# Prologue reordered, u's parts written into their slots, and drives read token by token, in a selective scan with a mixture of experts

## The edit

- `u_part` and the three-copy `u_slots_of` are gone. ACT casts u and its rest straight into slots 0 and 3, DVE or POOL writes the last part to slots 6 and 7; for half 0 DVE copies slots 0 and 3 to their two neighbours, for half 1 ACT's casts write three slots each.
- The 16 masks of the first span, 13 on DVE and 3 on POOL before, are all on DVE, in two halves of the blocks: the first ahead of scan 0, the second between scan 0 and scan 1.
- ACT computes the softplus's Abs and Exp ahead of the first cast of the projection; PE projects delta ahead of B and C. x's second half is loaded ahead of the constants, and its statistics come before the first half's normalisation.
- The second half's projections move from ahead of drive 0 to step 2; the first casts of B's rows, the turned x of half 1 and the casts of u's rows move into the loop of decays.
- A drive matmul reads `b_spread` as it lies (token, then 8 neighbouring states) and writes it through the strided order of the bank; before, it read it state by state with a stride over tokens and wrote runs of 16 tokens. The bank's layout is the same.
- The twelve matmuls on `u_rows` in steps 24 to 35 are gone, and those on zeros are 18 where 27 were.

```diff
-WARM = (5, 5, 5, 8, 4)
-WARM_FROM, WARM_UNTIL = 24, 36
-DVE_MASKS = 13
+WARM = (5, 1, 4, 2, 6)
...
 def u_hi(h):
-    nc.scalar.copy(u_part[:, 0, toks(h)], u[:, toks(h)])
+    many = (MID - HI) if h else 1
+    nc.scalar.copy(u_slots[:, :, HI:HI + many, :], repeated(blocks_of(u, h), many))
...
 def show_drive(i):
-    if WARM_FROM <= i < WARM_UNTIL:
-        nc.tensor.matmul(drive[i % 2][:, :], ident_bf[:, :], u_rows[...], ...)
-    to = drive[i % 2][:, :].rearrange("p (n q t) -> p q n t", n=GROUP, q=CBLOCKS)
+    to = drive[i % 2][:, :].rearrange("p (n q t) -> p q t n", n=GROUP, q=CBLOCKS)
     for n in range(CBLOCKS):
         q = w * CBLOCKS + n
         last = nc.tensor.matmul(to[:, n, :, :], u_rows[:, h * HBLOCKS + q, :],
-                                b_spread[k][:, :, q, first:first + GROUP].rearrange("p t n -> p n t"),
-                                start=True, stop=True)
+                                b_spread[k][:, :, q, first:first + GROUP], start=True, stop=True)
...
 # PE
 turn_zn(0)
+project_dt(0)
 project(0)
-project_dt(0)
...
-project(1)
-project_dt(1)
 keep_warm(WARM[4])
 show_drive(0)
...
+    if i == PROJECT_AT:          # 2
+        project_dt(1)
+        project(1)
...
 # DVE
+soft_positive(0)
 cb_rest_of(0)
+step_sizes(0)
 cb_lo(0)
-soft_positive(0)
+u_rest_of(0)
 b_slots_of(0)
-step_sizes(0)
-u_rest_of(0)
 u_lo(0)
-u_slots_of(0)
-mask_first_span()
+u_repeat(HI, MID)
+u_repeat(MID, LO)
+mask_first_span(0, 0, BLOCK)
 scan(0)
+mask_first_span(1, 0, BLOCK)
 for i in range(1, LAST):
...
-    if i == U_SLOTS_AT:
-        u_slots_of(1)
...
+FIRST_B_ROWS_AFTER, TURN_XN_AFTER, PROJECT_AT = (2, 7), 8, 2
```

More of the change, by code:

```diff
@@ L93 @@
 SLOTS = P // BLOCK
+HI, MID, LO = 0, 3, 6
 HBLOCKS = HTOK // BLOCK
@@ L213, in sandwich_kernel @@
         u_rest = soft_pos
-        u_part = sb("u_part", [P, PARTS, TOK], BF16)
         hidden = sb("hidden", [P, HIDDEN_RING, P])
@@ L321, in sandwich_kernel @@
         b_slots_ready = sem("b_slots_ready")
-        u_slots_ready = sem("u_slots_ready")
         u_turned = sem("u_turned")
@@ L325, in sandwich_kernel @@
         spread_masked = sem("spread_masked")
-        spread_masked_pool = sem("spread_masked_pool")
+        u_copied = sem("u_copied")
         z_turned = sem("z_turned")
@@ L386, in toks, with blocks_of, repeated @@
             return slice(h * HTOK, (h + 1) * HTOK)
+        def blocks_of(tile, h):
+            return tile[:, toks(h)].rearrange("p (q t) -> p q t", t=BLOCK)
+        def repeated(part, many):
+            return part.rearrange("p q (a t) -> p q a t", a=1).to_broadcast([P, HBLOCKS, many, BLOCK])
         def tiles(h):
@@ L398, in _ @@
             sp.dma_start(x_in[:, 0:HTILES, :], x_dram[:, 0:HTILES, :]).then_inc(x_loaded[0], 16)
+            sp.dma_start(x_in[:, HTILES:, :], x_dram[:, HTILES:, :]).then_inc(x_loaded[1], 16)
             sp.dma_start(early[:, :], early_in).then_inc(early_loaded, 16)
@@ L401, in _ @@
             sp.dma_start(late[:, :], late_in).then_inc(late_loaded, 16)
-            sp.dma_start(x_in[:, HTILES:, :], x_dram[:, HTILES:, :]).then_inc(x_loaded[1], 16)
             def c_rows_of(h):
@@ L475, in _ @@
             power_in(1)
[L476 to L482, removed]
             def normalise_z(j):
@@ L508, in u_rest_of @@
                 pool.wait_ge(u_hi_ready, 2)
-                nc.gpsimd.tensor_tensor(u_rest[:, later], u[:, later], u_part[:, 0, later], ALU.subtract).then_inc(u_rest_ready, 1)
+                nc.gpsimd.tensor_tensor(blocks_of(u_rest, 1), blocks_of(u, 1), u_slots[:, :, HI, :], ALU.subtract).then_inc(u_rest_ready, 1)
             def u_lo():
                 pool.wait_ge(u_mid_ready, 2)
-                nc.gpsimd.tensor_tensor(u_part[:, 2, later], u_rest[:, later], u_part[:, 1, later], ALU.subtract).then_inc(u_lo_ready, 1)
+                nc.gpsimd.tensor_tensor(u_slots[:, :, LO:, :], repeated(blocks_of(u_rest, 1), SLOTS - LO),
+                                        repeated(u_slots[:, :, MID, :], SLOTS - LO), ALU.subtract).then_inc(u_lo_ready, 1)
             def gate_exp(j):
@@ L570, in cb_mid, with soft_exp @@
                 nc.scalar.copy(cb_part[:, 1, toks(h)], cb_rest[:, toks(h)]).then_inc(cb_mid_ready, 1)
-            def soft(h):
+            def soft_exp(h):
                 part = soft_abs[:, toks(h)]
@@ L578, in soft, with soft_log @@
                 nc.scalar.activation(part, part, ACT.Exp, scale=-1.0).then_inc(soft_exp_ready, 1)
+            def soft_log(h):
+                part = soft_abs[:, toks(h)]
                 act.wait_ge(soft_exp_ready, h + 1)
@@ L583, in u_hi @@
                 act.wait_ge(u_ready, h + 1)
-                nc.scalar.copy(u_part[:, 0, toks(h)], u[:, toks(h)]).then_inc(u_hi_ready, 1)
+                wait_for(act, u_turned, HCHUNKS * h)
+                many = (MID - HI) if h else 1
+                nc.scalar.copy(u_slots[:, :, HI:HI + many, :], repeated(blocks_of(u, h), many)).then_inc(u_hi_ready, 1)
             def u_mid(h):
                 act.wait_ge(u_rest_ready, h + 1)
-                nc.scalar.copy(u_part[:, 1, toks(h)], u_rest[:, toks(h)]).then_inc(u_mid_ready, 1)
+                many = (LO - MID) if h else 1
+                nc.scalar.copy(u_slots[:, :, MID:MID + many, :], repeated(blocks_of(u_rest, h), many)).then_inc(u_mid_ready, 1)
             def b_rows(h, k):
@@ L624, in _ @@
             turn_xn(0)
+            soft_exp(0)
             cb_hi(0)
+            soft_log(0)
             act.wait_ge(late_loaded, 16)
@@ L628, in _ @@
             cb_mid(0)
-            soft(0)
-            turn_xn(1)
             act.wait_ge(a_exp_ready, 1)
@@ L633, in _ @@
             u_hi(0)
-            b_rows(0, 0)
             u_mid(0)
-            b_rows(0, 1)
             act.wait_ge(a_ready, 1)
@@ L666, in _ @@
             for d in range((GROUPS + TWICE) * GROUP + 1):
+                for k in range(2):
+                    if d == FIRST_B_ROWS_AFTER[k]:
+                        b_rows(0, k)
                 for w in range(HCHUNKS):
@@ L669, in _ @@
                         u_rows_of(0, w)
+                if d == TURN_XN_AFTER:
+                    turn_xn(1)
                 if d == CB_HI_AFTER:
@@ L672, in _ @@
                 if d == SOFT_AFTER:
-                    soft(1)
+                    soft_exp(1)
+                    soft_log(1)
                 if d == CB_MID_AFTER:
@@ L728, in project_dt @@
                 pe.wait_ge(w_dt_ready, 1)
+                pe.wait_ge(xnT_ready, h + 1)
+                wait_for(pe, b_rep_ready, 2 * h)
                 nc.tensor.matmul(dt_bank[h][:, 0:HTOK], w_dt[:, :], xnT[:, toks(h)], start=True, stop=True).then_inc(dt_shown, 1)
@@ L745, in turn_u @@
             def turn_u(h, w):
-                pe.wait_ge(u_slots_ready, h + 1)
+                pe.wait_ge(u_lo_ready, h + 1)
+                if h == 0:
+                    pe.wait_ge(u_copied, 2)
                 wait_for(pe, u_rows_ready, HCHUNKS * h + w - 1)
@@ L766, in show_drive @@
                 if w == 0 and first == 0:
[L768 to L771, removed]
+                    if h > 0 or k > 0:
                         pe.wait_ge(spread_loaded[h * SPANS + k], 16 * BLOCK)
+                if i < HCHUNKS:
+                    pe.wait_ge(spread_masked, w // 2 + 1)
                 if g == 0:
@@ L776, in show_drive @@
                 wait_for(pe, scanned, i - 1)
-                if WARM_FROM <= i < WARM_UNTIL:
-                    nc.tensor.matmul(drive[i % 2][:, :], ident_bf[:, :],
-                                     u_rows[:, 0:CBLOCKS, :].rearrange("p q d -> p (q d)"), start=True, stop=True)
-                to = drive[i % 2][:, :].rearrange("p (n q t) -> p q n t", n=GROUP, q=CBLOCKS)
+                to = drive[i % 2][:, :].rearrange("p (n q t) -> p q t n", n=GROUP, q=CBLOCKS)
                 for n in range(CBLOCKS):
@@ L1011, in u_rest_of @@
                 dve.wait_ge(u_hi_ready, h + 1)
-                nc.vector.tensor_tensor(u_rest[:, toks(h)], u[:, toks(h)], u_part[:, 0, toks(h)],
+                nc.vector.tensor_tensor(blocks_of(u_rest, h), blocks_of(u, h), u_slots[:, :, HI, :],
                                         ALU.subtract).then_inc(u_rest_ready, 1)
@@ L1016, in u_lo, with u_repeat @@
                 dve.wait_ge(u_mid_ready, h + 1)
-                nc.vector.tensor_tensor(u_part[:, 2, toks(h)], u_rest[:, toks(h)], u_part[:, 1, toks(h)],
-                                        ALU.subtract).then_inc(u_lo_ready, 1)
+                nc.vector.tensor_tensor(u_slots[:, :, LO:, :], repeated(blocks_of(u_rest, h), SLOTS - LO),
+                                        repeated(u_slots[:, :, MID, :], SLOTS - LO), ALU.subtract).then_inc(u_lo_ready, 1)
+            def u_repeat(first, beyond):
+                nc.vector.tensor_copy(u_slots[:, :, first + 1:beyond, :],
+                                      repeated(u_slots[:, :, first, :], beyond - first - 1)).then_inc(u_copied, 1)
             def b_slots_of(h):
```

(33 more changed lines are left out.)

## The computation

```python
def attn(x, ...):            # x is layer-normed; DIM 128, STATE 64, CHUNK 64
    xn = rmsnorm(x, norm_w)
    delta_lo, Bs, Cs = split(xn @ x_proj_w.T, [8, 72])
    delta = softplus(delta_lo @ dt_proj_w.T + dt_proj_b)
    A = -exp(A_log)                                  # [128, 64]
    def step(h, (dt, bt, ct, xt)):                   # chunks of 64 tokens, h from 0 in each
        h = exp(dt[..., None] * A) * h + dt[..., None] * bt[:, None, :] * xt[..., None]
        return h, einsum("mdn,mn->md", h, ct)
    return (y + x * D) @ out_proj_w.T
def ffn(x, ...):             # 8 experts, hidden 512, top 2 of a softmax gate
    h = gelu(einsum("td,edh->teh", x, W1) + b1)
    return einsum("ted,te->td", einsum("teh,ehd->ted", h, W2) + b2, cw)
x = x + layernorm(attn(layernorm(x)))
x = x + layernorm(ffn(layernorm(x)))
```

## The kernel as it stood

| what | value |
|---|---|
| measured time, median of 2 (227.39 and 229.14) | 228.26 us |
| profiled execution, time | 231.05 us |
| its span, slowest core (others from 220.9) | 229.2 us |
| PE, DVE, ACT, POOL busy | 205.3, 168.9, 102.9, 99.9 us |
| first scan starts, last scan starts | 24.14, 185.3 us |
| chain of work that ended last: PE, DVE, issue | 61%, 4%, 8% |

### Profiler output for the unedited kernel

The page is one execution under the profiler, slowest core; times in us unless marked ns, Lnnn a source line. Parts: engine busy times, 40 slices in busy tenths (PEclk is TensorE's granted clock), DMA queues, the critical chain, the costliest instruction groups (busy, mean ns, idle before and its releaser), DMA issues.

```text
span 229.2 us, 3259 instructions; the slowest of 8 cores (220.9 to 229.2 us)
## 1 busy us (share of the span) xinstructions
PE 205.3 (90%) x1032; PEld 127.7 (56%) x1035; DVE 168.9 (74%) x321; ACT 102.9 (45%) x263; POOL 99.9 (44%) x94
## 2 busy tenths in 40 slices
PE   5846998678899999879999999999999989999991
PEld 1423432122444336435667667666578669999991
DVE  5489799999998993697854985486994897635313
ACT  2386776994399524043131222132311335666660
POOL 7129028767475662407432562474353464220000
PEclk9997755555555555755559955597956999999998
DMA  4020290200002920000000000000000000000000
GB/s 99 0 32 17 70 280 31 33 1 0 0 16 61 261 57 14 9 3 0 0 0 0 0 3 0 0 3 3 0 13 0 3 0 0 11 5 1 14 0 11
DMA packets 9465, 6.02 MB, mean 26 GB/s; under 512 B 2264, under 2 KB 8424, under 8 KB 9448
## 3 DMA queue, kind: packets, MB, share of 16 engines
q1 hardware_dynamic: 9448, 5.82, 10.2%
HBM read 4.96 MB, written 0.46 MB: 24 GB/s over the span
## 4 chain that ended last, share of the span: by engine, by line
PE 61%; issue 8%; DVE 4%; ACT 0%; POOLq 0%; POOL 0%; DVEq 0%; ACTq 0%
PE drive L784 16%; PE h_bank L864 12%; PE y_bank L877 10%; PE c_rows L803 9%; PE misc L826 5%; PE drive L779 2%; PE drive L877 2%; DVE state L1062 1%; PE drive L864 1%; PE c_rows L864 1%; PE misc L844 1%; PE h_bank L750 1%; PE misc L836 1%; DVE attn_shift L1100 1%; DVE term L1078 0%
## 5 line engine op out<-in xcount | busy, mean ns | idle before, releaser
L530 POOL TENSOR_TENSOR y_acc<-y_acc,term 128x512 f32<-128x512 f32 x56 | 71.2, 1273 | 53.9 <-DVE term L1078 53.6
L1062 DVE TENSOR_TENSOR_SCAN state<-decay,drive 128x512 f32<-128x512 f32 x64 | 77.8, 1216 | 20.7 <-PE drive L784 16.5
L784 PE MATMUL drive<-b_spread,u_rows 128*128 128x128 bf16 x256 | 66.6, 394 | 6.7 <-DVE state L1062 4.4
L651 ACT ACTIVATE hidden<-h_bank,late 128x128 f32<-128x128 f32 x96 | 31.4, 364 | 67.3 <-PE h_bank L864 66.5
L617 ACT ACTIVATE decay<-delta,a_neg 128x252 f32<-128x252 f32 (+1 forms) x88 | 45.5, 592 | 10.7 <-DVE state L1062 9.2
L784 PEld LDWEIGHTS drive<-b_spread,u_rows 128*128 128x128 bf16 x256 | 29.7, 123 | 31.6 <-DVE state L1062 12.4
L864 PE MATMUL h_bank<-z2T,w_up 128*128 128x128 f32 x192 | 38.0, 329 | 0.0
L1078 DVE TENSOR_TENSOR term<-state,c_rows 128x512 f32<-128x512 f32 x56 | 37.2, 664 | 0.0
L803 PE MATMUL c_rows<-c_sb,chunk_rows 12*128 12x512 bf16 (+1 forms) x64 | 34.9, 545 | 0.4 <-DVE term L1078 0.4
L864 PEld LDWEIGHTS h_bank<-z2T,w_up 128*128 128x128 f32 x192 | 30.5, 226 | 6.7 <-issue 6.1
L877 PE MATMUL y_bank<-w_down,hidden 128*128 128x128 f32 x192 | 31.4, 318 | 0.4 <-ACT hidden L651 0.4
(11 more groups left out here) (155 smaller groups left out, 178.0 us busy)
## 6 DMA issues: line engine op xcount, KB each, us to landing
w_up<-in_W SPq DMA_DIRECT2D x1, 2048.0 KB
w_down<-in_W SPq DMA_DIRECT2D x8, 256.0 KB
b_spread<-b_rep SPq DMA_DIRECT2D x48, 8.0 KB
x_in<-in_x SPq DMA_DIRECT2D x2, 128.0 KB, 2.9
out<-z_tok SPq DMA_DIRECT2D x4, 64.0 KB, 1.6
c_parts_dram<-cb_part SPq DMA_DIRECT2D x2, 96.0 KB, 2.3
c_sb<-c_parts_dram SPq DMA_DIRECT2D x6, 32.0 KB
late<-in_late SPq DMA_DIRECT2D x1, 160.5 KB, 3.5
```

The source lines that it names most:

```text
L530: nc.gpsimd.tensor_tensor(sums, sums, term[:, a % TERM_RING, :, :], ALU.add).then_inc(term_added, 1)
L651: nc.scalar.activation(hidden[:, unit % HIDDEN_RING, :], up_bank(unit)[:, 0:P], ACT.Gelu, bias=b_up[:, e, k:k + 1]).then_inc(hidden_ready, 1)
L784: last = nc.tensor.matmul(to[:, n, :, :], u_rows[:, h * HBLOCKS + q, :], b_spread[k][:, :, q, first:first + GROUP].rearrange("p t n -> p n ...
L1062: nc.vector.tensor_tensor_scan(state[:, i % STATE_RING, :], decay[:, decay_slot(h, g), w, :, :].rearrange("p n t -> p (n t)"), drive[i % 2 ...
```

## A guess before measuring

The prediction took DVE to bound the scan until about step 35 and PE beside the experts. Its terms, 12 + 1 + 1.9 + 0.5, about 15.5 us off 228.3, gave 212.5 us, between 203 and 221.

## Timing with the edit

New time over old: 0.906, so faster.

| | before | after |
|---|---|---|
| median, beside each other | 230.52 us (227.39 to 231.99, 10 runs) | 207.87 us (206.55 to 208.22, 11 runs) |
| ratio, 95% interval | | 0.906 (0.902 to 0.910) |
| profiled execution, time and span | 231.05 and 229.2 us | 206.78 and 204.9 us |
| mean granted clock of PE, slowest core | 0.720 | 0.787 |
| PE and DVE busy | 205.3 and 168.9 us | 176.5 and 165.1 us |

The account below looks back on a forecast made before the run.

Parts of the forecast that it names:

- Where PE is the limit: Scan steps: DVE has no gap until about step 35, so faster drives gain nothing; beside the experts PE sets the step.
- The old price is the strided read's: Drives beside the experts: four matmuls take 0.85 us at either clock, put down to the strided read of b_spread.
- The step that failed: 0.43 to 0.48 us for four drives at half clock: Drives with the contiguous read: four matmuls should take 0.43 to 0.48 us at half clock, less at full clock.
- the way to no gain: Drives: writing the bank with a stride costs as much as reading did; about 227 us; within 2% was given 0.08.
- The term of 12 us for 31 steps at 0.4 us: Steps beside the experts: about 31 steps, each 0.4 us shorter through faster drives, some 12 us in all.
- a possible addition: Experts: a higher granted clock, since PE's stretches get denser, could bring more; no size given.
- The floor: Steps with full clock: gains beyond 0.4 us each meet DVE's own 1.9 us per step.
- The second half's u copy, 1.9 us: DVE in a stretch without gaps: the copy of the second half's u to slots goes, saving 1.9 us.
- The prologue about even, half a microsecond gained: Prologue: shorter copies and softplus 1.3 us earlier, against masks of perhaps 7 us for 4.78; 0.5 us in the sum.
- The twelve matmuls on u_rows, which only kept PE busy in steps 24 to 35 and went: 1 us at most: Matmuls on u_rows: removing them saves 1 us at most, where PE is the limit.
- The sum: Whole kernel: 12 + 1 + 1.9 + 0.5, about 15.5 us off 228.3, so 212.5 us.

## Review

### Why the prediction was right, and where it wasn't

The main cause, outright: the drive matmuls read `b_spread` in runs of 8 neighbouring states and no longer with a stride of 1,024 bytes between columns. With that order alone the kernel before went from 231.12 to 209.36 us; with that order alone undone the changed kernel went from 207.87 to 219.75. It works on the steps beside the experts in two ways: four drives take 0.54 us at full clock instead of 0.96, and PE gets more of the full clock there (on the slowest cores, from 98 to 120 us: 0.50 before, 0.94 after, 0.57 after with the old order, 0.72 before with the new one).

- **Where PE is the limit.** The forecast said that faster drives are worth nothing until the experts run beside the scan, and pay from step 35 on. That held for the changed kernel: with the old order put back in it, scan 36 starts 0.2 us later and the last scan 14.0 us later. It did not hold for the kernel before, where the new order alone started scan 36 already 4.4 us earlier (96.06 against 100.42 us): there the matmuls on u_rows had made PE the limit from step 24 on.
- **The old price is the strided read's.** The forecast read it from 0.85 us for four drives at either clock (0.96 to the next start) against 0.12 us for a plain matmul of 128 columns at half clock. It held: the changed kernel with the strided read and a plain write took 0.97 us at half and 0.96 at full clock. The Trainium skill, "SBUF — State Buffer", section "Specifications (TRN2)", says that SBUF has lines of 16 bytes and wants at least two hits per line for full bandwidth; the traces agree, as reads in runs of 8 bf16 values with a plain write took 0.58 and 0.32 us.
- **The step that failed: 0.43 to 0.48 us for four drives at half clock.** They took 0.96 us there, unchanged, and even with a plain write 0.58. The new order moved the stride from the read to the write: each column now lands 256 bytes from the last in the bank, and that costs 0.38 us per four at half clock (0.96 against 0.58 with the plain write) and 0.22 at full clock (0.54 against 0.32). The forecast had this as the way to no gain, with the write costing as much as the read did. That is true at half clock alone. The drive with the strided read takes the same time at both levels, the one with the strided write scales with the clock, so they tie at 1.2 GHz and part at 2.4. The Trainium skill, "PSUM — Partial Sum Buffer", section "Specifications (TRN2)", gives PSUM lines of 8 bytes and says that any non-contiguous pattern slows matmuls significantly; the traces agree with 0.96 against 0.58 us.
- **The term of 12 us for 31 steps at 0.4 us was built on the wrong clock.** At half clock the saving is nil, at full clock 0.42 us per four drives. Yet scans 36 to 63 gained 19.2 us instead of 12, and on the slowest cores 13.8 of them go when the old order is put back. A good part of these came through the clock, which the forecast named only as a possible addition, without a size; in this the number was lucky. With PE's time filled up by plain matmuls to what the old drives took at full clock, the changed kernel took 211.4 us, 3.5 more; with the old drives themselves it took 219.75. The difference of 8.4 us (7.3 by the two runs of the old order that enter its ratio) goes with the granted clock (0.90 against 0.57 from 98 to 120 us, 1.00 against 0.94 from 120 to 150, 1.00 against 0.66 from 150 to 164). On the slowest cores' spans the clock's share is 7.5 us and that of the shorter drives 5.4; on the quickest cores' they are 4.1 and 6.5.
- **The floor.** DVE's own time per step was forecast to cap the gain, at 1.9 us. It does, at 1.71 us per step (scans 24 to 32 after the change): DVE is busy 28.93 of 30 us from 120 to 150 us, where it was busy 19.91. This fits that the rest of the change, worth 11.4 us on the old order of the drives, is worth only 1.5 us on the new one; no run shows it to be the whole reason.
- **The second half's u copy, 1.9 us.** Held: from scan 16 to scan 17 the lead grows from 1.0 to 2.8 us.
- **The prologue about even, half a microsecond gained.** The masks took 6.4 us (3.22 and 3.20) for the 7 estimated, the first scan starts 5.0 us earlier and the second 1.9. Of that, 0.9 us is given back at scan 4, whose drive waits behind the second half's projections, which held PE for 1.9 us. What is left is 1.0 us.
- **The twelve matmuls on u_rows, which only kept PE busy in steps 24 to 35 and went: 1 us at most.** The changed kernel with them put back took 208.4 us, which can't be told from 207.87. Where they did cost was on the old order: steps 24 to 32 took 1.92 us with them and take 1.71 without. At half clock PE's 0.98 + 0.53 + 0.41 us of drives, C's row and fill is longer than DVE's step, and at scan 33 DVE waits for what PE is behind. The lead grows from 2.8 us at scan 17 to 4.7 at scan 32 and 6.1 at scan 33, with the old order put back as well (5.9 at scan 33), so this stretch gave 3.3 us. No run took these matmuls out by themselves. The forecast took DVE for the limit in all of that stretch, which was not so in its second half.
- **The sum.** The four terms add up to 15.4 us, and 228.3 less that is 212.9, not 212.5. By the lead of the scans they came to 19.2 us beside the experts for 12, 3.3 for 1, 1.8 for 1.9 and 1.0 for 0.5, 25.3 together, of which the part behind the last scan gave 1.1 back.

The measured 207.87 us lies 4.6 us below the forecast of 212.5, on the side of the higher clock, and inside 203 to 221. The gain was missed by more, 22.65 us for 15.5, as the kernel before took 230.52 us beside it and not 228.26.

### What to carry to other kernels

If a matmul takes the same time at both levels of the granted clock, as these drives did (0.96 and 0.96 us), suspect the read of its operand, and try to read in runs, even if the write into the bank has to be strided: here the strided write took 0.96 us at half clock too, but 0.54 at full clock. When such a matmul stands among others, look at the granted clock by stretch as well as at its duration, since part of what the reordering is worth may come through the clock (4.1 to 8.4 us here, beside 3.5 to 6.5 for the shorter drives); put plain matmuls of the old length in its place to tell the two apart. After the gain, see which engine is the limit, because the other parts of the change may then be worth far less than they were alone (1.5 us here for 11.4).

### What the hardware showed that was not expected

- Four bf16 matmuls of 128 columns, start to the next start, at half and full clock: strided read, written in runs of 16 or plainly, 0.96 and 0.96 us; read in runs of 8 with the write strided by 256 bytes 0.96 and 0.54 us; read in runs of 8 with a plain write 0.58 and 0.32 us. The strided write adds about one array cycle per column: 0.38 us for 512 columns is 0.9 cycle each at 1.2 GHz, 0.22 us is 1.0 at 2.4 GHz (an estimate from these four times).
- A PE that the profile shows busy all the time may be held at half clock. With the old drives in the changed kernel it was busy 21.66 of 22 us from 98 to 120 at 0.57; with the new drives behind plain matmuls it was busy just as long, 21.66 of 22 us, at 0.90, and from 120 to 164 us at 1.00. The Trainium skill, "TensorE: Matmul & The Clock Gate", section "What's actually happening", has the gate follow how busy PE was; the profile's busy time is not that measure here, and which property of the strided read the gate sees was not separated.
- Extra work on PE can be free: with the twelve matmuls of 512 columns on u_rows put back, the clock from 52 to 80 us was 0.68 instead of 0.50, and the time 208.4 us instead of 207.87.
